# A dynamic convolution moved into the attention's loop, image by image, with half of its weighing and all its sums on GpSimd

**Profiler page.** One profiled execution on the slowest core, in us unless ns is written; L12 is line 12 of the kernel. 1 busy time (PEld: TensorE's weight loads), 2 busy tenths in 40 slices (PEclk: granted clock), 3 DMA queues, 4 the chain that ended last, 5 costly groups with the idle time before them and its releaser, 6 DMA issues.

```text
span 581.1 us, 7266 instructions; the slowest of 8 cores (572.4 to 581.1 us)
## 1 busy us (share of the span) xinstructions
PE 422.0 (73%) x2449; PEld 303.4 (52%) x2449; DVE 391.6 (67%) x866; ACT 215.6 (37%) x445; POOL 150.3 (26%) x190
## 2 busy tenths in 40 slices
PE   2354969999783589989997779955526643766997
PEld 2221335559663366666775658745413242444797
DVE  3699563947552557777749697987886988764332
ACT  2242332122151435887666101100417870553322
POOL 4220023030000500243551754584500063100000
PEclk9665969798776879999997769976655857677699
DMA  5400001866569755541034407483000007500000
GB/s 132 90 1 1 1 0 56 264 191 172 173 198 248 165 119 139 138 118 24 2 131 157 136 0 254 149 227 125 1 1 0 1 24 195 164 0 1 1 1 15
DMA packets 38791, 55.39 MB, mean 95 GB/s; under 512 B 6572, under 2 KB 34706, under 8 KB 37730
## 3 DMA queue, kind: packets, MB, share of 16 engines
q1 hardware_dynamic: 38322, 54.73, 32.8%
q10 hardware_dynamic: 432, 0.20, 0.1%
HBM read 37.42 MB, written 12.44 MB: 86 GB/s over the span
## 4 chain that ended last, share of the span: by engine, by line
PE 36%; DVE 30%; SPq 13%; DMA 8%; issue 5%; ACT 4%; POOL 3%; ACTq 0%; DVEq 0%; POOLq 0%
PE ps L1432 3%; SPq L533 3%; PE ps L1123 3%; PE ps L1422 3%; PE ps L1084 3%; DVE arena L2086 3%; DMA scr_relw_low<-arena 3%; PE ps L1176 3%; SPq L577 2%; DMA arena<-in_L_ffn_b_dram 2%; SPq L583 2%; DVE arena L2227 2%; SPq L571 2%; PE ps L953 2%; PE ps L966 2%
## 5 line engine op out<-in xcount | busy, mean ns | idle before, releaser
L1783 DVE TENSOR_REDUCE nmx<-ps 128x2 f32<-128x512 f32 x96 | 63.4, 679 | 49.4 <-PE ps L935 49.4
L1456 ACT ACTIVATE arena<-ps 128x512 f32<-128x512 f32 x96 | 56.1, 589 | 63.6 <-PE ps L953 63.3
L935 PE MATMUL ps<-k_slot,q_slot 112*128 112x256 f32 x192 | 47.0, 339 | 21.4 <-issue 9.5
L935 PEld LDWEIGHTS ps<-k_slot,q_slot 112*128 112x128 f32 x192 | 34.1, 218 | 30.4 <-issue 18.0
L953 PE MATMUL ps<-q_slot,k_slot 114*128 114x256 f32 x192 | 45.6, 324 | 2.9 <-DMA q_slot<-nmx_rows 2.0
L953 PEld LDWEIGHTS ps<-q_slot,k_slot 114*128 114x128 f32 x192 | 32.4, 209 | 9.1 <-ACT arena L1456 5.2
L1123 PE MATMUL ps<-arena,wqkv 96*96 96x512 f32 x64 | 34.3, 703 | 1.6 <-issue 1.6
L844 POOL TENSOR_TENSOR arena<-arena 96x256 f32<-96x256 f32 x30 | 20.7, 725 | 53.4 <-ACT arena L1586 53.4
L2086 DVE TENSOR_TENSOR arena<-arena 128x1728 f32<-128x1728 f32 x16 | 32.4, 2035 | 1.0 <-DMA arena<-v_rows 0.9
L966 PE MATMUL ps<-arena 128*17 128x256 f32 x384 | 27.1, 402 | 0.0
L1586 ACT ACTIVATE arena<-arena,dw_sb 96x256 f32<-96x256 f32 x60 | 26.6, 498 | 0.3 <-POOL arena L851 0.3
(11 more groups left out here) (335 smaller groups left out, 1009.6 us busy)
## 6 DMA issues: line engine op xcount, KB each, us to landing
arena<-v_rows SPq DMA_DIRECT2D x16, 864.0 KB, 6.3
k_slot<-arena SPq DMA_DIRECT2D x12, 192.0 KB
k_slot<-scr_k_top SPq DMA_DIRECT2D x12, 192.0 KB, 3.7
q_slot<-scr_q_top SPq DMA_DIRECT2D x12, 192.0 KB, 4.9
arena<-in_L_ffn_w_dram SPq DMA_DIRECT2D x1, 2304.0 KB, 9.9
q_slot<-arena SPq DMA_DIRECT2D x18, 96.0 KB, 2.2
res<-in_x_dram SPq DMA_DIRECT2D x4, 384.0 KB, 5.6
v_rows<-arena SPq DMA_DIRECT2D x8, 192.0 KB, 2.0
```

The costliest lines, as they stand in the source:

```text
L935: last = nc.tensor.matmul(ps[:, SCORE_BANKS[j % 3], st * S:(st + 1) * S], q[0:-2, st * P:(st + 1) * P], k[0:-2, :], start=True, stop=True)
L1456: nc.scalar.activation(probs[:, i % 8, :], ps[:, 2 + i % 2, :], ACT.Exp).then_inc(a.p_ready, 1)
L1783: vec.tensor_reduce(mine, ps[:, SCORE_BANKS[j % 3], :].rearrange("p (t s) -> p t s", s=S), AX, ALU.max, negate=True).then_inc(a.mx_ready, 1)
```

**Starting point.**

| what | us |
|---|---|
| time, median of 3 runs (lowest, highest) | 582.76 (582.73, 584.57) |
| the profiled execution, its own time | 582.97 |
| its span, slowest core (core 7) | 581.1 |
| busy: PE 422.0, DVE 391.6, ACT 215.6, POOL 150.3 | of 581.1 |
| first and last turned score matmul (line 953) | 159.3, 311.4 |
| first and last weighing of values (line 2086) | 309.0, 402.3 |

**Reference program.**

```python
def _L1_conv_ref(...):
    attn = jnp.einsum('bnsd,bntd->bnst', q * scale, k)
    attn = (... + rel_h[..., :, None] + rel_w[..., None, :]).reshape(B, nH, S, S)
    out = jnp.einsum('bnst,bntd->bnsd', softmax(attn), v)
    return out @ w_proj + b_proj

def _sdconv(query, dw_w, pw_w, pw_b, ak_w, ak_b, pt_w, pt_b):   # 12 heads, K = 9 taps, 16 channels a head
    dw = conv_general_dilated(x, dw_w, padding=[(4, 4)], feature_group_count=d)
    pw = jnp.einsum('bhil,hoi->bhol', dwg, pw_w) + pw_b
    ca = (pw.transpose(0, 2, 1) * query).reshape(b, l, H, IPG)
    kern = jnp.einsum('blhi,hki->blhk', ca, ak_w) + ak_b
    w = jax.nn.softmax(kern, axis=-1)
    v = query @ pt_w.T + pt_b
    win = jnp.pad(v, ...)[:, idx]                                # nine neighbours of each position
    return jnp.einsum('blkhd,blhk->blhd', winh, w)
```

**Modification.** The dynamic convolution of image b becomes a chain of steps tied to step 12 b of the attention's loop (norm at 29 to 33, values at 35, convolution at 39 to 41, logits at 44, softmax to 48, weighing at 52 to 55, sums at 57 and 60, statistics at 66). The loop's program runs 56 steps past the last head instead of 15. All images are convolved by 36 matmul instructions (merged taps) in place of ScalarE's and GpSimd's taps. Values, convolution and logits of an image share one PSUM bank, number 7, which the scores give up: they have two banks instead of three. Buffers are two deep and lie behind the slots, so nothing waits for a slot. VectorE weighs the first half image in three parts, GpSimd the second half; GpSimd makes the sums of both halves in six adds each. In front of the loop the keys are projected, split and stored ahead of the queries, and ScalarE issues the loads of image 1's slots (first half of the heads) beside SyncE. The feed-forward weights are quantised inside the loop's last steps, and the norm of images 0 to 6 for that layer starts before image 7 is summed.

```diff
-    SCORE_BANKS = (0, 1, 7)
-    TAIL = 15
-    NORM_AT, TAPS_AT, POINT_AT = 42, 45, 64
-    KERN_AT = (85, 103)
-    VALUES_AT = (84, 87, 92, 98)
-    HALVES_AT = (92, 95, 102, 105)
+    SCORE_BANKS, CONV_BANK = (0, 1), 7
+    TAIL = 56
+    VARIANCE_AT, POWER_AT, NORM_AT = 29, 30, 31
+    TURN_AT, COPY_AT = 32, 33
+    VALUES_AT, VALUES_COPY_AT = 35, 36
+    CONV_AT, GATE_AT = (39, 40, 41), 42
+    KERN_AT, MAXIMA_AT, EXP_AT, SOFTMAX_AT = 44, 45, 46, 48
+    WEIGH_AT, POOL_WEIGH_AT = (52, 53, 55), 52
+    SUM_AT = (57, 60)
+    STATS_AT = 66
+    LAST = (NB - 1) * NH
+    RANGES_AT, QUANTISE_AT = (LAST + 33,), (LAST + 37,)
+    FIRST_ROWS_AT, FIRST_POWERS_AT = (LAST + 55,), (LAST + 58,)
...
+        def weighed(b, st, part):
+            ks = slice(part * EACH_WEIGH, (part + 1) * EACH_WEIGH)
+            by_head = windows[b % RING][st][:, ks, :].rearrange("p k (h d) -> p k h d", d=D)
+            weights = kern[:, b % RING, st, :, ks].rearrange("p h k -> p k h").unsqueeze(3).to_broadcast([P, EACH_WEIGH, NH, D])
+            return by_head, by_head, weights
...
# TensorE
-                    after(pe, a.mx_ready, j - 2)
+                    after(pe, a.mx_ready, j - 1)
...
+            def convolve(b, part):
+                if part == 0:
+                    pe.wait_ge(sp_merged, 1)
+                    pe.wait_ge(sp_vpad, b + 1)
+                steps = [(kc, k) for kc in range(KC) for k in range(KW)]
+                for kc, k in steps[part * EACH_CONV:(part + 1) * EACH_CONV]:
+                    last = nc.tensor.matmul(ps[0:CH, CONV_BANK, kc * S:(kc + 1) * S], merged[:, kc, k, :],
+                                            qpad[0:CH, kc, b % RING, k:k + S], start=k == 0, stop=k == KW - 1)
...
# GpSimd
-            for b in range(SPREAD_BATCHES):
-                add_taps(b)
...
+            def weigh_values(b):
+                pool.wait_ge(v_loaded[OWN * (b % RING) + 1], 16 * (b // RING + 1))
+                pool.wait_ge(sp_weights, b + 1)
+                for part in range(len(WEIGH_AT)):
+                    last = pool.tensor_tensor(*weighed(b, 1, part), ALU.mult)
+                last.then_inc(sp_pool_used, 1)
+
+            def sum_values(b, st):
+                n, window, row = SUM_STEPS * (OWN * b + st), windows[b % RING][st], res[:, OWN * b + st, :]
+                pool.wait_ge(sp_pool_used if st else sp_used, b + 1)
+                after(pool, sp_added, n)
+                pool.tensor_tensor(gsum[:, 0:2, :], window[:, 0:2, :], window[:, 4:6, :], ALU.add).then_inc(sp_added, 1)
+                pool.tensor_tensor(gsum[:, 2:4, :], window[:, 2:4, :], window[:, 6:8, :], ALU.add).then_inc(sp_added, 1)
+                pool.wait_ge(sp_added, n + 1)
+                pool.tensor_tensor(gsum[:, 0, :], gsum[:, 0, :], window[:, 8, :], ALU.add).then_inc(sp_added, 1)
+                pool.wait_ge(sp_added, n + 3)
+                pool.tensor_tensor(gsum[:, 0:2, :], gsum[:, 0:2, :], gsum[:, 2:4, :], ALU.add).then_inc(sp_added, 1)
+                pool.wait_ge(sp_added, n + 4)
+                pool.tensor_tensor(gsum[:, 0, :], gsum[:, 0, :], gsum[:, 1, :], ALU.add).then_inc(sp_added, 1)
+                pool.wait_ge(sp_added, n + 5)
+                pool.tensor_tensor(row, gsum[:, 0, :], row, ALU.add).then_inc(sp_added, 1)
...
# ScalarE, within the projections (load_half, load_constants are SyncE's former helpers, now with the engine as argument)
+                if u == REL_FROM[1]:
+                    act.wait_ge(k_stored, 16 * 2)
+                    act.wait_ge(a_stored, 16 * 5)
+                    act.wait_ge(spread_ready, 16 * 4)
+                    load_constants(act, 1)
+                elif u == REL_FROM[1] + 2:
+                    load_half(act, 1, k_slot[1], 0, K_PARTS)
+                elif u == REL_FROM[1] + 4:
+                    act.wait_ge(q_low_stored, 16)
+                    load_half(act, 1, q_slot[1], 0, Q_PARTS)
+                elif u in (V_FROM, V_FROM + 2):
+                    pair = slice(u - V_FROM, u - V_FROM + 2)
+                    load_half(act, 1, q_slot[1], 0, REL_PARTS[pair], 3 + u - V_FROM)
...
# VectorE
+            def behind_batch(b):
+                extremes(b - 1)
+                if b == NB - 2:
+                    sum_statistics(NB - 1)
+                    sum_variances(NB - 1, 1)
+
+            norm_all(ln2f, step, False, after_batch=behind_batch, variances=False)
```

More of the change, by code:

```diff
@@ L209, in conv_attn_hybrid_kernel, with conv_view @@
         zc_t = raw_view(CH, [KC, C])
[L212 to L227, removed]
+        RING = 2
+        conv_at = SLOTS_AT + 6 * SLOT
+        def conv_view(parts, shape):
+            nonlocal conv_at
+            n = 1
+            for d in shape:
+                n *= d
+            conv_at += n
+            return view(conv_at - n, parts, shape)
+        merged = conv_view(CH, [KC, KW, CH])
+        qpad = conv_view(CH + 1, [KC, RING, SP_])
+        catt = conv_view(CH + 1, [KC, RING * S])
+        kern = conv_view(P, [RING, OWN, NH, KW])
+        kmax = conv_view(P, [RING, OWN, NH])
+        ksum = conv_view(P, [RING, OWN, NH])
+        v_tok = conv_view(P, [RING, OWN, C])
+        gsum = conv_view(P, [4, C])
+        windows = [[conv_view(P, [KW, C]) for _ in range(OWN)] for _ in range(RING)]
         zeros = view(AR - PAD * C, NB, [PAD * C])
@@ L340, in conv_attn_hybrid_kernel @@
         LEAD = NH
-        SCORE_BANKS = (0, 1, 7)
-        TAIL = 15
-        NORM_AT, TAPS_AT, POINT_AT = 42, 45, 64
-        TAP_ADDS = KC * SPREAD // 2 + 2 * KC
+        SCORE_BANKS, CONV_BANK = (0, 1), 7
+        TAIL = 56
         LAST_STEP = NB * NH + TAIL
-        KERN_AT = (85, 103)
-        VALUES_AT = (84, 87, 92, 98)
-        HALVES_AT = (92, 95, 102, 105)
[L351 to L377, removed]
+        VARIANCE_AT, POWER_AT, NORM_AT = 29, 30, 31
[9 more added lines that the diff above has]
+        FIRST_ROWS_AT, FIRST_POWERS_AT = (LAST + 55,), (LAST + 58,)
+        EACH_CONV, EACH_WEIGH = KC * KW // len(CONV_AT), KW // len(WEIGH_AT)
         def hooks(*steps):
@@ L501, in conv_attn_hybrid_kernel @@
         V_UNITS = NT // 2
-        units = [(what, kc, n) for kc in range(KC) for what in ("q", "k", "rh", "rw") for n in range(NBLK)]
+        units = [(what, kc, n) for kc in range(KC) for what in ("k", "q", "rh", "rw") for n in range(NBLK)]
         REL_FROM = [units.index(("rh", kc, 0)) for kc in range(KC)]
@@ new lines, in part_rows, with load_constants, load_ones @@
+        def part_rows(slot, j):
+            return slot[j:KR:7, :, :].bitcast(fp32)
+        def load_constants(eng, i):
+            for j in range(4):
+                eng.dma_start(part_rows(k_slot[i], 3 + j),
+                             spread[3 + j:KR:7, :].unsqueeze(1).to_broadcast([IMG, NH, S])).then_inc(oh_loaded[i], 16)
+            load_ones(eng, k_slot[i][KR:KR + 2, :, :], oh_loaded[i])
+        def load_ones(eng, rows, done):
+            eng.dma_start(rows.bitcast(fp32).rearrange("p n (t s) -> p (n t) s", s=P),
+                         ones[0:2, :].unsqueeze(1).to_broadcast([2, SLOT // P, P])).then_inc(done, 16)
@@ new lines, in conv_attn_hybrid_kernel, with load_parts @@
+        Q_PARTS, K_PARTS = ("q_top", "q_low", "q_top"), ("k_top", "k_top", "k_low")
+        REL_PARTS = ("relh_top", "relw_top", "relh_low", "relw_low")
+        KEYS_1, QUERIES_1, BIASES_1 = (k_top[1], k_top[1], k_t[1]), (q_top[1], q_low, q_top[1]), (relh_top[1], relw_top[1], relh[1], relw[1])
+        def load_parts(eng, b, slot, names, first=0):
+            for j, name in enumerate(names):
+                eng.dma_start(part_rows(slot, first + j),
+                             scr[name][:, b * S:(b + 1) * S].rearrange("(d n) s -> d n s", d=D)).then_inc(att.loaded[b % 3], 16)
@@ new lines, in load_half, with copy_half @@
+        def load_half(eng, b, slot, kc, names, first=0):
+            for j, name in enumerate(names):
+                eng.dma_start(part_rows(slot, first + j)[:, kc * HC:(kc + 1) * HC, :],
+                             by_half(name)[kc][:, :, b * S:(b + 1) * S]).then_inc(att.loaded[b % 3], 16)
+        def copy_half(eng, b, slot, kc, tiles, first=0):
+            for j, tile in enumerate(tiles):
+                eng.dma_start(part_rows(slot, first + j)[:, kc * HC:(kc + 1) * HC, :],
+                             tile[:, b * S:(b + 1) * S]).then_inc(att.loaded[b % 3], 16)
@@ L547, in _ @@
             FROM_2, FROM_3 = slice(2 * S, TOK), slice(3 * S, TOK)
[L549 to L584, removed]
             sp.wait_ge(v_padded, 16 * 2)
@@ L692, in store_values, with move_values @@
-            def store_values(b):
-                sp.wait_ge(sp_vpad, b + 1)
-                sp.dma_start(v_rows[b * SP_ + PAD:b * SP_ + PAD + S, :].rearrange("(t p) c -> p t c", p=P), v_tok[:, b % 2, :, :])\
-                  .then_inc(v_stored[b % 2], 16)
+            def move_values(b):
+                r, uses = b % RING, b // RING
+                sp.wait_ge(sp_vpad, b + 1)
```

(134 more changed lines are left out.)

276 lines of the change are left out of this document (88 added, 188 removed).

**Estimate beforehand.** The prediction took TensorE to bound the attention's loop and GpSimd the tail behind it. Its terms, +38 - 10 - 35 - 5 = -12 us, gave about 571 us, 80% range 552 to 592 us.

**After the run.** Change in run time: -0.58%.

The changed kernel takes 580.99 us (median of 10 runs) against 583.03 us of the kernel before: ratio 0.9942, 95% interval 0.9917 to 0.9966, so 0.6% or 3.4 us less. The ratio leaves out the executions in which the cores of one die ran at a lower granted clock than the others; the two medians, which hold them, differ by 2.0 us. The forecast was 12 us less, range 552 to 592 us.

What follows compares the result with a forecast made beforehand.

Steps and rivals of the forecast that it cites:

- the loop grows by the moved work: Attention loop, bound by TensorE: merged convolution of images 0 to 4 +29 us, values and logits +13 us; about +38 us.
- earlier loads in front: Before the loop, 170 to 210 us: TensorE idles 18 of 40 us for image 1's loads; earlier loads give back about 10 us.
- the stretch from the last head to the last sum: Behind the loop: GpSimd sets it, images 4 to 7 take 56 to 66 us plus 5 us, against 100: -35 us.
- the next norm overlaps: End of the tail: the norm of seven images overlaps with the last sums by about 5 us.
- The way to a slower kernel: In the loop: two score banks tie TensorE to VectorE, GpSimd falls behind; loop +55 us, kernel 592 us; slower 0.26.
- heads pass at about one per us: In the attention's loop of the kernel before: about one head per us, so 12 us an image.

**Why the prediction had the direction right and the size wrong.**

**The main cause.** The moved convolution gains nothing in all; the 3.4 us come from the new front (keys projected and stored first, ScalarE loading image 1 beside SyncE). With the front of before put back, the changed kernel took 1.0014 [0.9997, 1.0032] of the time before; with the new front alone, the kernel before took 0.9906 [0.9864, 0.9947]. The account of the moved convolution, from the trace of the changed kernel with the old front against the kernel before, medians of eight cores: the heads end 26.6 us later (309.4 to 336.0 us), the stretch from there to the last sum is 17.2 us shorter (98.9 to 81.7 us), and the next norm ends 8.3 us sooner behind it (18.1 to 9.8 us). That is +1.1 us, and +0.8 us was measured.

The terms of the forecast beside what was measured (us; the front as a difference of the kernels' times, the others from these medians):

| term | forecast | measured |
|---|---|---|
| the loop grows by the moved work | +38 | +26.6 |
| earlier loads in front | -10 | -4.2 |
| the stretch from the last head to the last sum | -35 | -17.2 |
| the next norm overlaps | -5 | -8.3 |
| sum | -12 | -3.1 |

The moved work by itself was forecast at -2 us (+38, -35 and -5) and measured at about +1 us. Two terms failed. The front gave less than half of its 10 us, and with 5.8 us it makes most of the 8.6 us by which the total missed. The stretch behind the loop gave half of its 35 us. That error, 18 us, was the largest, but the loop grew 11 us less than forecast, and so little of it is seen in the total. That these two nearly cancel is luck.

**The loop grows by TensorE's convolution: the mechanism right, the size too large, 38 us forecast, 27 us measured.** The forecast added 8 us an image for five images, less what was there, and the values' and logits' matmuls as if none of them had been in the loop. On core 7, with the front of before, the loop holds 176 matmuls more than before (1179, before 1003): 132 of the convolution, 4 of the norm, and 40 of values and logits instead of 80 to 96, because another 40 were in the loop already. TensorE's busy time there rose by 28.5 us (131.8 to 160.3 us), 0.16 us for each added matmul where the forecast had 0.22 us; its idle time fell by 5.1 us. With five of nine taps left out, the heads ended 13.6 us earlier, so the added matmuls are paid for in the loop. TensorE is busy 18.84 us of 20 between 250 and 270 us.

**Earlier loads gain 10 us: this step failed in its size, 4.2 us measured in the changed kernel and 5.5 us in the kernel before.** The stall itself was sized well: the idle time between 170 and 210 us fell from 18.0 to 7.4 us on core 7, by 10.6 us. The forecast put nothing against it, and the first score comes 7.1 us later. In SyncE's program, stores and image 1's copies now stand among image 0's loads; which of them delays the first score, and whether the order of the keys or ScalarE's loads removed the stall, was not separated. With the front alone in the kernel before, the first score came 6.6 us later and the heads ended 5.5 us earlier.

**Behind the loop GpSimd alone sets the end, 65 us in place of 100: this step failed in its mechanism.** It measured 81.4 us in place of 98.9 us, so it gave back 17 us and not 35. The operations had about their forecast durations; most of the missing 16 us lies between them. On core 7, from the last turned score at 331.3 us to the end of the last sum at 411.0 us: 7.8 us until GpSimd starts image 4 (it still sums image 3); four times 13.6 us of products and sums, 54.4 us; 8.1 us in three waits for VectorE; 4.9 us of the next norm's powers, put between the last image's two halves, and 0.7 us of another power. That is 75.9 us of 79.7; the rest is operations that ran longer than alone. The forecast took one engine's sum as the length of a stretch in which two engines hand each other work. TensorE takes 48 us (331 to 379 us, 41.8 us of it busy) up to the end of the last three images' convolutions, and image 7's logits, softmax, product and sums can follow only then. To leave out GpSimd's product, 16.3 us of that stretch, shortened it by 5.7 us; to leave out five of nine taps on TensorE shortened it by 6.1 us. So with either engine lightened the stretch still takes some 75 us. Both together were not tried.

Part of what the stretch did gain may be due to neither the moved weighing nor the moved sums. In the kernel before, VectorE's last two weighings stand behind its work on the feed-forward weights, which first waited for their load (timeline of core 7, the first three lines VectorE, the last GpSimd):

```profile
396.64 2.10 DVE L2067 TENSOR_REDUCE arena<-arena 128x192 f32<-128x1152 f32 x1 [3.90 <-DMA arena<-in_L_ffn_b_dram]
398.65 1.74 DVE L2068 TENSOR_REDUCE arena<-arena 96x2 f32<-96x1536 f32 x1
400.43 3.83 DVE L2086 TENSOR_TENSOR arena<-arena 128x1728 f32<-128x1728 f32 x2
...
404.33 1.80 POOL L865 TENSOR_TENSOR arena<-arena 128x768 f32<-128x768 f32 x1 [7.39 <-DVE arena L2086]
```

That wait and the two reductions are 7.7 us, from 392.7 to 400.4 us. After the change the same reductions start at 366.0 us, without a wait, while TensorE still has image 7 to convolve. So an estimate from these rows is that up to 7.7 of the 17.2 us come from the earlier weights; no run separates them.

**TensorE's clock in that stretch.** Before the change TensorE worked on the last three images almost without a gap and at full clock; core 7:

```profile
345.00:377.00 32.00, 31.76 (x167) 25.60 (x165) 26.40 (x34) 3.23 (x6) 12.80 (x15) 1.00 0.49 174
```

After it they come one by one, with VectorE's and ScalarE's steps on the shared bank in between, and the mean granted clock falls from 1.00 (2.4 GHz throughout) to 0.89 and 0.74, so that part of the time is at the lower level of 0.5 (1.2 GHz):

```profile
345.00:360.00 15.00, 13.78 (x67) 11.55 (x68) 7.34 (x19) 1.95 (x4) 12.68 (x15) 0.89 0.39 100
360.00:380.00 20.00, 15.50 (x58) 11.44 (x56) 15.57 (x27) 1.47 (x3) 16.43 (x17) 0.74 0.38 143
```

Image 5's convolution took 7.96 us, and image 7's 9.81 us at a granted clock of 0.81, behind a stretch of 9.1 us in which TensorE was busy 5.3 us. The forecast had taken 8.0 us for each.

**The next norm overlaps with the last sums: right in direction, 5 us forecast, 8.3 us measured.**

**The way to a slower kernel** was said to be GpSimd and the two score banks inside the loop, 55 us of growth (which with the other terms makes 588 us and not the 592 us stated). Neither happened. GpSimd kept pace, with 13.6 us of work for an image that takes TensorE some 25 us there (its products start at 244.2, 270.1, 293.9 and 318.9 us on core 7). TensorE waited 2.6 us in all for VectorE's maxima. The forecast also had heads pass at about one per us, 12 us an image. That is a misreading: in the kernel before, core 7 makes 25 turned score matmuls, two a head, between 250 and 270 us, so a head takes 1.6 us and an image 19 us:

```profile
L953 PE MATMUL ps<-q_slot,k_slot x25: 276/283/387, 249.8 to 268.3; 114*128 114x256 f32 x25
```

**What stays open.** To set VectorE's third weighing part ahead of the next image's gate made the stretch behind the loop 1.5 us shorter and the loop 7 us longer, at a granted clock of 0.91 in parts of it; the longer waits of TensorE there, 7.9 instead of 4.9 us on core 7, are for VectorE's norm of a later image. Why that norm came later, and what part of the 7 us the clock has, wasn't isolated.

**What to carry to other kernels.**

When a stage that fills idle engines behind a loop is moved into a loop already bound by one of them, its work there is paid for, less only what fits into the idle time of that engine (here 28.5 us of added work made the loop 23.4 us longer on core 7); the gain is only what the stretch behind the loop loses, and that is to be read as a chain between engines, not as one engine's sum. In a program of fixed order, look at what stands in front of an operation: a part of one image placed behind a gate of the next makes one engine wait for another's next piece. When a stall is to be removed by loading earlier, put down what comes later for it: here a stall of 10.6 us went and the first score came 7.1 us later. If a change has two separable parts, time each alone before crediting the larger one.

**What the runs showed of the hardware.**

VectorE's and GpSimd's operations take longer in some stretches in which both work. GpSimd's three products of an image took 3.53 us as a rule, and 5.20 us from 373.41 us on, while VectorE ran these on SBUF operands (timeline of core 7 after the change):

```profile
372.17 1.69 DVE L1980 TENSOR_SCALAR arena<-arena 96x768 f32<-96x768 f32 x2
...
373.78 1.41 DVE L1982 TENSOR_SCALAR arena<-ident,arena 96x96 f32<-96x96 f32 x2
375.12 2.42 DVE L1990 TENSOR_TENSOR arena<-arena 128x576 f32<-128x576 f32 x2
```

The two weighing parts in the last line took 2.42 us, where one alone has a median of 0.75 us. With GpSimd's product left out, the same two parts of image 6 took 1.43 us:

```profile
372.35 1.43 DVE L1990 TENSOR_TENSOR arena<-arena 128x576 f32<-128x576 f32 x2
```

Image 7's two parts took 2.42 us in that kernel too, beside GpSimd's sums. So VectorE's operation is slower while GpSimd works beside it; through what, no run here isolates. The Trainium skill, GPSIMD Engine Reference, section Architecture, says that GpSimd's physical read and write ports to SBUF are shared with VectorE; the trace agrees with that as far as it goes.

The product of 576 fp32 elements took 1.2 us (median) on GpSimd and 0.75 us on VectorE in the same kernel, a ratio of 1.6. The Trainium skill, GPSIMD Engine Reference, section Elementwise — side-by-side cycle accounting, gives 4497 against 2293 ns for an add of 2048 elements, a ratio of 1.96; for these smaller products with a broadcast operand the measured ratio is lower.
